# Decoder block on eight cores: one share for the down weights' last quarter, another z order, engine queues set anew

## Chip, cores and metric

The kernel runs on the 8 cores of one Trainium2 chip, each core with its own rows of x and a full copy of the weights; the cores don't talk to each other. The metric is the device time in microseconds of the slowest core. PE is the matrix engine, DVE the vector engine, ACT the scalar engine, POOL the general one, SP the queue that issues most transfers.

## The reference

Per token row (256 rows a core, D = 512), with every norm without weights:

```python
x = x + tanh(g_xattn) * einsum(fp8(layernorm(x)), fp8_128x128(ctx))   # fp8: block scales of 128
h = layernorm(x)
h_bitlinear(x, w): xq = 8-bit absmax(fwht(x)); wq = clip(round(w / mean|w|), -1, 1) * mean|w|; return xq @ wq.T
x = x + tanh(g_ffn) * h_bitlinear(silu(h_bitlinear(h, w_gate)) * h_bitlinear(h, w_up), w_down)
```

w_gate and w_up are 2048 x 512, w_down is 512 x 2048. The scale of a weight needs the sum of all its magnitudes before any of it can be rounded. fwht is the normalised Walsh-Hadamard transform of a row.

## The kernel before

A core holds its 256 tokens as T = 2 tiles of 128 partitions, and each of the three weights (m = 0 gate, 1 up, 2 down) as four quarters of 128 x 2048 in `raw`. SP issues x, ctx, the Hadamard matrix and then the twelve quarters of 1 MB in order. Everything else is written out by hand: each engine has a list of calls, executed in that order, and semaphores between them.

- **Head.** x is centred and scaled to fp8 codes (`x_scaled`, `x_step`, `x_up`, `x_codes`), ctx likewise (`ctx_turned` and `ctx_spread` on PE find the block steps for two quarters of ctx at a time, h = 0, 1). `transpose_x(t)` (L1154) turns the codes, ACT copies them (`keep_xT`, L484), and `attend(t, k)` (L1165) makes four accumulating products per tile. `keep_warm(n)` (L1132) issues n products of ones into an unused bank; one product leaves two records in the profile.
- **Weights.** `w_abs(m, i)` (ACT L475, DVE L993) sums the magnitudes of share i. A weight has five shares, as the last quarter is cut into two halves. `w_spread(m)` (PE L1145) adds them over the partitions, `w_scale(m)` (DVE) makes mean and reciprocal, `w_round(m, i)` (ACT L480, POOL L386, DVE L798) rounds a piece to int16 and `w_clamp` (POOL L391, DVE L803) makes it ternary. `SUMMED_BY` and `ROUNDED_BY` say which engine takes which.
- **First sum and rotation.** `first_sum(t)` (DVE L809) adds the attention, `second_statistics` and POOL's `second_rsqrt` make the norm, the row is turned and rotated by the Hadamard matrix in two parts, hi (ACT L538) and lo (DVE L832), `row_scale` makes its step and `quant` (ACT L543) its codes. `first_output(t)` puts the sum into the output tile; `OUTPUT_BY` names its engine.
- **Gate and up.** For each of eight (tile, group of 512) s: `gate(s)`, `up(s)` (PE L1209), `silu(s)` (ACT L554), `times_up(s)` (DVE L862), `transpose_a(s)` (PE L1136), `high_part(s)` (ACT L561), `low_part(s)` (DVE L869), `transform(s)` (PE). The transform over the groups is finished by sums and differences (`pair`, `cross`, `last_bit`) on DVE and POOL.
- **Down.** Each tile's row maximum gives `second_scale`; `round_z(n)` rounds group n (`Z_ROUNDED_BY`), `transpose_z(n)` turns it, `keep_zqT(n)` copies it (ACT L575, L577; `Z_TURNED_KEPT_BY`), and `down(step, i)` (PE L1276) multiplies the i-th group of `Z_ORDER` by its part of the down weight. Step 0 is tile 0, steps 1 and 2 the halves of tile 1. `final_half` (DVE L987) scales and adds, and SP stores it.

`BANKS` lists the uses of PE's eight result banks in PE's order; each use waits until the one before it in that bank has been read.

Of the kernel before, what the change touches and what calls it, by code (L numbers as in the profile page):

```python
# [10 lines left out]
ALU = mybir.AluOpType  # L11
ACT = mybir.ActivationFunctionType
AX_X = mybir.AxisListType.X
# [20 lines left out]
OUTPUT_BY = ("dve", "pool")  # L34
# [3 lines left out]
Z_ROUNDED_BY = ("pool", "act", "act", "pool", "act", "dve", "act", "pool")  # L38
Z_TURNED_KEPT_BY = ("act", "act", "act", "act", "act", "act", "act", "act")
# [10 lines left out]
def gated_cross_block(nc, inputs, gates, w_gate, w_up, w_down, hadamard, identity, out):  # L50
# [21 lines left out]
    with es:  # L72
# [139 lines left out]
        Z_ORDER = [3, 2, 1, 0, 4, 6, 5, 7]  # L212
# [3 lines left out]
        def turn(s):  # L216
# [3 lines left out]
        BANKS = (("gate", 0, 1), ("gate", 3, 2), ("gate", 2, 3), ("gate", 1, 4), ("up", 0, 1), ("up", 1, 2), ("turn", 0, 4),  # L220
                 ("gate", 4, 3), ("turn", 1, 2), ("up", 2, 1), ("had", 0, 5), ("up", 3, 3), ("turn", 2, 4), ("had", 1, 6),
                 ("turn", 3, 1), ("had", 2, 7), ("up", 4, 2), ("had", 3, 5), ("gate", 5, 3), ("gate", 6, 4), ("turn", 4, 2),
                 ("up", 5, 1), ("gate", 7, 3), ("turn", 5, 1), ("up", 6, 4), ("had", 4, 6), ("turn", 6, 2), ("up", 7, 3),
                 ("had", 5, 7), ("turn", 7, 1), ("had", 6, 5), ("had", 7, 6), ("z", 3, 4), ("z", 2, 2), ("z", 1, 3),
                 ("down", 0, 7), ("z", 0, 4), ("z", 4, 1), ("z", 6, 2), ("down", 1, 5), ("down", 2, 6), ("z", 5, 3),
                 ("z", 7, 4))
# [113 lines left out]
        def _(pool):  # L340
# [100 lines left out]
            signed(7, 10, 2)  # L441
            signed(0, 4, 1)
            signed(4, 6, 1)
            signed(6, 10, 2)
# [15 lines left out]
            w_clamp(2, 2)  # L460
            round_z(3)
            w_clamp(2, 3)
            round_z(0)
# [4 lines left out]
        def _(act):  # L468
# [143 lines left out]
            first_total(0)  # L612
            centred(0)
            first_total(1)
# [3 lines left out]
            gates_limited()  # L618
            x_scaled(0)
            x_step(0)  # L620
            ctx_scaled(0)
            ctx_step(0)
            ctx_step(1)
            ctx_scaled(2)
            ctx_step(2)
            x_scaled(1)
# [17 lines left out]
            quant(1)  # L644
            w_round(1, 3)
            silu(0)
            silu(3)
            silu(2)
            silu(1)
            w_round(1, 4)  # L650
            keep_xqT(1)
            high_part(0)
            w_round(1, 7)
            silu(4)
            high_part(1)
            w_abs(2, 1)
            high_part(2)
            w_abs(2, 4)
            high_part(3)
            w_abs(2, 3)  # L660
            w_abs(2, 0)
            w_abs(2, 2)
            silu(5)
            silu(6)
            high_part(4)
            identity_narrowed()
            silu(7)
            high_part(5)
            w_round(2, 1)
            w_round(2, 2)  # L670
            high_part(6)
            keep_y(4)
# [728 lines left out]
```

## Time and profile before

| | before |
|---|---|
| median of 2 runs | 85.2 us (84.91 to 85.49) |
| profiled execution | 84.29 us, span 82.5 us on core 0 |
| spans of the eight cores | 81.4 to 82.5 us |
| busy, core 0: PE, DVE, ACT, POOL | 66.2, 66.9, 67.7, 49.2 us |

The span runs from the first to the last instruction of a core. A timeline row gives a start, the time that the row covers, the engine, the line and the operation, how many instructions it merges, and in brackets the idle time ahead of it with what ended it. An instruction's time reaches over the start of the next on its engine, so a queue advances a little faster than the sum of the times.

### The profile page before, as it was taken

What the parts mean: (1) busy time and instruction counts of PE and PEld (TensorE: products, weight loads), DVE (VectorE), ACT (ScalarE), POOL (GpSimd) and SP (SyncE); (2) the same over time, 40 slices, a digit from 0 to 9 for tenths busy, and PEclk for the clock granted to TensorE, in tenths of its full rate; (3) what the DMA queues carried; (4) which work ended last, traced back from release to release, by engine and by line L of the source; (5) the groups of instructions that cost most, each with busy time, mean ns of one, the idle gap of its engine ahead of it and who ended that gap; (6) DMA issues with size and microseconds to landing.
All of it is one profiled execution on the core that took longest, in us unless ns stands there. A gap on an engine that the chain in (4) does not pass through costs nothing.

```text
span 82.5 us, 1228 instructions; the slowest of 8 cores (81.4 to 82.5 us)
## 1 busy us (share of the span) xinstructions
PE 66.2 (80%) x348; PEld 45.5 (55%) x348; DVE 66.9 (81%) x153; ACT 67.7 (82%) x109; POOL 49.2 (60%) x70
## 2 busy tenths in 40 slices
PE   3600245789999998997999999999998899699950
PEld 3400034688464436884455778756386687447840
DVE  2035899999994979969999998999999999789540
ACT  1587697997992897997997999999999999995500
POOL 4002468999995899999009100944999949921100
PEclk9999999999999888889999999999999999999999
DMA  0967999999999989999999500000000000000133
GB/s 0 300 149 230 338 338 298 326 342 369 334 342 302 334 326 381 318 346 342 350 350 334 203 0 0 0 8 0 0 0 0 0 0 0 0 0 4 33 102 127
DMA packets 3465, 14.89 MB, mean 181 GB/s; under 512 B 386, under 2 KB 1154, under 8 KB 1922
## 3 DMA queue, kind: packets, MB, share of 16 engines
q1 hardware_dynamic: 3312, 14.75, 54.9%
q8 instruction: 3, 0.05, 0.3%
q10 hardware_dynamic: 146, 0.07, 0.3%
q14 instruction: 4, 0.03, 0.1%
HBM read 14.29 MB, written 0.52 MB: 180 GB/s over the span
## 4 chain that ended last, share of the span: by engine, by line
PE 36%; ACT 26%; DVE 16%; issue 9%; DMA 8%; SPq 1%; DVEq 0%; ACTq 0%
ACT ternary L475 13%; PE bank L1165 10%; PE bank L1276 8%; DMA ctx_sb<-own_dram 8%; PE bank L1209 6%; ACT ternary L480 4%; PE bank L1154 4%; ACT hi L561 3%; PE bank L1136 3%; DVE cols L914 3%; ACT raw L584 2%; PE bank L1132 2%; PE bank L1263 1%; ACT stage L554 1%; DVE x_sb L987 1%
## 5 line engine op out<-in xcount | busy, mean ns | idle before, releaser
L475 ACT ACTIVATE ternary<-raw 128x2048 bf16<-128x2048 f32 (+1 forms) x12 | 19.4, 1628 | 0.0
L1209 PE MATMUL bank<-ternary,xqT 128*128 128x512 bf16 x64 | 15.7, 380 | 0.0
L391 POOL TENSOR_SCALAR ternary<-ternary 128x2048 bf16<-128x2048 int16 (+1 forms) x6 | 10.9, 1823 | 5.7 <-DVE ternary L798 4.3
L480 ACT ACTIVATE ternary<-raw,cols 128x2048 int16<-128x2048 f32 (+1 forms) x7 | 11.3, 1633 | 1.8 <-DVE cols L790 1.8
L386 POOL TENSOR_SCALAR ternary<-raw,cols 128x2048 int16<-128x2048 f32 (+1 forms) x5 | 9.0, 1812 | 1.2 <-DVE cols L790 1.2
L1165 PE MATMUL bank<-ctx_sb,stage 128*128 128x512 f32 x16 | 8.8, 693 | 0.0
L1209 PEld LDWEIGHTS bank<-ternary,xqT 128*128 128x128 bf16 x64 | 5.8, 97 | 5.3 <-DVE ternary L803 0.4
L1276 PE MATMUL bank<-ternary,raw 128*128 128x256 bf16 (+1 forms) x48 | 7.9, 308 | 0.8 <-ACT raw L575 0.8
L1132 PE MATMUL bank<-ones 128*128 128x128 f32 x30 | 6.9, 403 | 1.3 <-DVE cam L695 1.3
L373 POOL TENSOR_SCALAR ctx_sb<-ctx_sb,cols 128x128 f32<-128x128 f32 x16 | 7.6, 493 | 0.0
L1172 PE MATMUL bank<-had_w,hi 128*128 128x256 f32 x24 | 6.8, 317 | 0.2
L1132 PEld LDWEIGHTS bank<-ones 128*128 128x128 f32 x30 | 6.1, 299 | 1.4 <-DVE cam L695 1.3
L1136 PE MATMUL bank<-ident,a_sb 128*128 128x128 f32 x40 | 6.2, 278 | 0.5 <-DVE a_sb L862 0.3
L411 POOL TENSOR_TENSOR raw<-raw 128x256 f32<-128x256 f32 x4 | 2.9, 736 | 6.1 <-DVE raw L882 6.0
L1117 PE MATMUL bank<-ident,cam 128*128 128x128 f32 x2 | 0.9, 461 | 6.8 <-DVE cam L705 6.8
L418 POOL TENSOR_TENSOR raw<-raw 128x512 f32<-128x512 f32 x3 | 4.8, 1598 | 2.4 <-DVE raw L891 2.4
L1136 PEld LDWEIGHTS bank<-ident,a_sb 128*128 128x128 f32 x40 | 4.6, 140 | 2.6 <-DVE a_sb L862 1.8
L1173 PE MATMUL bank<-had_w,lo 128*128 128x256 f32 x24 | 6.0, 281 | 0.0
L1276 PEld LDWEIGHTS bank<-ternary,raw 128*128 128x128 bf16 x48 | 4.4, 98 | 2.5 <-DVE raw L882 1.0
L869 DVE TENSOR_TENSOR lo<-bank,hi 128x512 fp32r<-128x512 f32 x8 | 5.4, 682 | 0.4 <-ACT hi L561 0.2
L862 DVE TENSOR_TENSOR a_sb<-bank,stage 128x512 f32<-128x512 f32 x8 | 5.5, 683 | 0.1
L882 DVE TENSOR_TENSOR raw<-raw,bank 128x512 f32<-128x512 f32 x8 | 5.3, 682 | 0.1
(129 smaller groups left out, 164.6 us busy)
## 6 DMA issues: line engine op xcount, KB each, us to landing
raw<-w_gate_dram SPq DMA_DIRECT2D x4, 1024.0 KB, 14.3
raw<-w_up_dram SPq DMA_DIRECT2D x4, 1024.0 KB, 24.2
raw<-w_down_dram SPq DMA_DIRECT2D x4, 1024.0 KB, 32.2
ctx_sb<-own_dram SPq DMA_DIRECT2D x4, 256.0 KB, 6.4
x_sb<-own_dram SPq DMA_DIRECT2D x2, 256.0 KB, 3.4
out_dram<-x_sb SPq DMA_DIRECT2D x4, 128.0 KB, 2.2
ident<-identity_dram ACTq DMA_DIRECT2D x1, 64.0 KB, 3.5
had<-hadamard_dram SPq DMA_DIRECT2D x1, 64.0 KB, 7.3
```

Of the source, the lines that this page charges most:

```text
L373: last = pool.tensor_scalar(ctx_sb[:, at:at + P], ctx_sb[:, at:at + P], cdq[:, KB * k + n:KB * k + n + 1], 0.0, ALU.mult, ALU.add)
L386: pool.tensor_scalar(piece(quotient, m, i), piece(raw, m, i), winv[:, m:m + 1], 0.0, ALU.mult, ALU.add).then_inc(rounded["gpsimd"][m], 1)
L391: pool.tensor_scalar(piece(ternary, m, i), piece(quotient, m, i), 1.0, -1.0, ALU.min, ALU.max).then_inc(ternary_done[m][i], 1)
L475: act.activation(share(ternary, m, i), share(raw, m, i), ACT.Abs, accum_out=wpart[:, SHARES * m + i:SHARES * m + i + 1]).then_inc(summed[" ...
L480: act.activation(piece(quotient, m, i), piece(raw, m, i), ACT.Copy, scale=winv[:, m:m + 1]).then_inc(rounded["scalar"][m], 1)
L1132: pe.matmul(bank[7][:, 0:P], ones[:, :], ones[:, :], start=True, stop=True)
L1136: last = pe.transpose(dst[:, P * k:P * (k + 1)], src[:, P * k:P * (k + 1)], ident[:, :])
L1165: last = pe.matmul(bank[3 + t][:, :], xT[:, t, P * k:P * (k + 1)], ctx_sb[:, D * k:D * (k + 1)], start=(k == 0), stop=(k == KB - 1))
L1172: pe.matmul(dst, hi[:, s, P * i:P * (i + 1)], had_w[:, window:window + n, :], start=first, stop=False)
L1173: return pe.matmul(dst, lo[:, s, P * i:P * (i + 1)], had_w[:, window:window + n, :], start=False, stop=last)
L1209: last = pe.matmul(dst[:, :], xqT[:, k, P * t:P * (t + 1)], ternary[:, m, at:at + D], start=(k == 0), stop=(k == KB - 1))
L1276: last = pe.matmul(bank_of("down", step)[:, 0:size], zqT[:, t, P * o:P * (o + 1)], ternary[:, 2, at:at + size], start=(i == 0 and o % 4 == ...
```

## The change

It does five things.

1. The down weight has four shares: its last quarter is summed by one `w_abs` of 2048 columns on ACT in place of two of 1024. `share`, `w_sum` and `w_spread` take the number of shares from `SUMMED_BY[m]`.
2. Tile 0's z groups go in the order 2, 0, 1, 3 instead of 3, 2, 1, 0; group 2 is rounded by POOL and group 0 by ACT, each the other way before. Group 5 of tile 1 is copied by DVE instead of ACT.
3. Piece 1 of the gate weight is rounded by DVE instead of POOL, piece 1 of the up weight by POOL instead of DVE.
4. Tile 0's `first_output` goes from DVE to POOL, tile 1's from POOL to DVE, where it stands at the end.
5. The lists of all four engines, and with them `BANKS`, get another order. Among it: `keep_warm` stands before `ctx_turned(1)` (3) and behind `attend(0, 0)` (4) instead of before `transpose_x(0)` (4), before `attend(0, 0)` (3) and before `transpose_codes(0)` (4); ACT copies x tile 1 before it sums the last gate share; PE's `w_spread(2)` stands ahead of `transpose_a(4)`.

The diff, cut to its core (the rest moves calls by a place or two in the same way):

```diff
-OUTPUT_BY = ("dve", "pool")
+OUTPUT_BY = ("pool", "dve")
-Z_ROUNDED_BY = ("pool", "act", "act", "pool", "act", "dve", "act", "pool")
-Z_TURNED_KEPT_BY = ("act", "act", "act", "act", "act", "act", "act", "act")
+Z_ROUNDED_BY = ("act", "act", "pool", "pool", "act", "dve", "act", "pool")
+Z_TURNED_KEPT_BY = ("act", "act", "act", "act", "act", "dve", "act", "act")
 SUMMED_BY = (("vector", "scalar", "scalar", "scalar", "vector"),
              ("scalar", "scalar", "scalar", "vector", "scalar"),
-             ("scalar", "scalar", "scalar", "scalar", "scalar"))
-ROUNDED_BY = (("scalar", "gpsimd", "gpsimd", "gpsimd"),
-              ("vector", "vector", "vector", "scalar", "scalar", "gpsimd", "vector", "scalar"),
+             ("scalar", "scalar", "scalar", "scalar"))
+ROUNDED_BY = (("scalar", "vector", "gpsimd", "gpsimd"),
+              ("vector", "gpsimd", "vector", "scalar", "scalar", "gpsimd", "vector", "scalar"),
...
-            first, size = (QW * i, QW) if i < QUARTERS - 1 else (QW * (QUARTERS - 1) + half * (i - QUARTERS + 1), half)
+            whole = i < QUARTERS - 1 or len(SUMMED_BY[m]) == QUARTERS
+            first, size = (QW * i, QW) if whole else (QW * (QUARTERS - 1) + half * (i - QUARTERS + 1), half)
...
-        Z_ORDER = [3, 2, 1, 0, 4, 6, 5, 7]
+        Z_ORDER = [2, 0, 1, 3, 4, 6, 5, 7]
...
@@ POOL @@
-            w_round(0, 1)
             second_rsqrt(0)
-            w_round(0, 2)
+            w_clamp(0, 1)
+            second_rsqrt(1)
+            first_output(0)
             w_round(0, 3)
-            second_rsqrt(1)
-            w_clamp(0, 1)
             w_clamp(0, 3)
-            first_output(1)
+            w_round(1, 1)
             w_clamp(1, 6)
...
@@ ACT @@
             w_abs(0, 1)
+            gates_kept()
             w_abs(0, 2)
-            gates_kept()
+            keep_xT(1)
             w_abs(0, 3)
-            keep_xT(1)
             w_round(0, 0)
             w_abs(1, 0)
             high_h2(0)
+            w_abs(1, 1)
             high_h2(1)
-            w_abs(1, 1)
...
@@ DVE @@
             w_scale(0)
-            gate_constant()
+            w_round(0, 1)
             first_sum(0)
             second_statistics(0)
-            first_output(0)
+            first_sum(1)
             w_clamp(0, 0)
-            first_sum(1)
+            low_h2(0)
             second_statistics(1)
-            low_h2(0)
-            low_h2(1)
+            gate_constant()
             w_clamp(0, 2)
             row_maximum(0)
+            low_h2(1)
             row_scale(0)
...
             z_codes(7)
+            keep_zqT(5)
             final_half(0, 0)
+            final_scale(1)
+            first_output(1)
             final_half(0, 1)
-            final_scale(1)
...
@@ PE @@
             ctx_spread(0)
+            keep_warm(3)
             ctx_turned(1)
             ctx_spread(1)
+            gates_spread_out()
+            transpose_x(0)
+            attend(0, 0)
             keep_warm(4)
-            transpose_x(0)
-            gates_spread_out()
-            keep_warm(3)
-            attend(0, 0)
             attend(0, 1)
...
-            keep_warm(4)
             transpose_codes(0)
...
-            transpose_a(4)
             up(5)
             w_spread(2)
+            transpose_a(4)
+            transpose_a(5)
             gate(7)
-            transpose_a(5)
             up(6)
```

## Rows read from the trace of the kernel before

**Rows 1.** The chain of waits, core 0: start us, us, what; its down products.

```profile
70.86 1.02 PE bank L1276 x4
...
77.41 1.76 PE bank L1276 x16
```

**Rows 2.** Timeline of PE, core 0, head: start us, us, what.

```profile
10.51 0.60 PE L1122 MATMUL bank<-cols,ones 128*128 128x8 f32 x2 [0.88 <-DVE cols L770]
12.10 0.48 PE L1117 MATMUL bank<-ident,cam 128*128 128x128 f32 x1 [0.98 <-DVE cam L705]
...
16.91 2.08 PE L1154 MATMUL bank<-ternary,stage 128*128 128x128 f32 x8 [0.83 <-DVE stage L740]
...
19.43 1.65 PE L1132 MATMUL bank<-ones 128*128 128x128 f32 x6
20.87 2.80 PE L1165 MATMUL bank<-ctx_sb,stage 128*128 128x512 f32 x4
23.51 1.05 PE L1154 MATMUL bank<-ternary,stage 128*128 128x128 f32 x8
...
26.12 0.28 PE L1145 MATMUL bank<-cols,ones 128*128 128x5 f32 x2
26.26 4.16 PE L1165 MATMUL bank<-ctx_sb,stage 128*128 128x512 f32 x8
```

**Rows 3.** Timeline of ACT, core 0.

```profile
19.02 0.60 ACT L484 ACTIVATE stage<-bank 128x512 f32<-128x512 f32 x1 [0.47 <-PE bank L1154]
...
27.02 2.00 ACT L480 ACTIVATE ternary<-raw,cols 128x2048 int16<-128x2048 f32 x1 [1.83 <-DVE cols L790]
...
32.05 0.60 ACT L538 ACTIVATE hi<-bank 128x512 fp32r<-128x512 f32 x1 [0.47 <-PE bank L1136]
...
36.33 0.68 ACT L543 ACTIVATE a_sb<-bank,cols 128x511 f32<-128x511 f32 x1
...
38.96 0.69 ACT L543 ACTIVATE a_sb<-bank,cols 128x511 f32<-128x511 f32 x1 [0.43 <-DVE cols L847]
...
45.09 0.60 ACT L561 ACTIVATE hi<-bank 128x512 fp32r<-128x512 f32 x1 [0.57 <-PE bank L1136]
...
51.56 1.08 ACT L475 ACTIVATE ternary<-raw 128x1024 bf16<-128x1024 f32 x1
...
52.60 1.93 ACT L475 ACTIVATE ternary<-raw 128x2048 bf16<-128x2048 f32 x1
...
58.01 0.35 ACT L599 ACTIVATE ident<-ident 128x128 bf16<-128x128 f32 x1
```

**Rows 4.** Timeline of DVE, core 0.

```profile
26.95 0.74 DVE L809 SCALAR_TENSOR_TENSOR x_c<-bank,cols,x_c 128x512 f32<-128x512 f32 x1
...
28.76 0.58 DVE L816 TENSOR_SCALAR x_sb<-x_c,cols 128x512 f32<-128x512 f32 x1
...
41.20 0.75 DVE L798 TENSOR_SCALAR ternary<-raw,cols 128x1024 int16<-128x1024 f32 x1
...
79.30 0.89 DVE L987 SCALAR_TENSOR_TENSOR x_sb<-bank,cols,x_sb 128x256 f32<-128x256 f32 x2 [1.46 <-PE bank L1276]
```

**Rows 5.** Timeline of POOL, core 0.

```profile
27.09 1.97 POOL L386 TENSOR_SCALAR ternary<-raw,cols 128x2048 int16<-128x2048 f32 x1 [1.21 <-DVE cols L790]
...
66.15 0.69 POOL L427 TENSOR_SCALAR raw<-raw,cols 128x512 f32<-128x512 f32 x1
68.21 2.23 POOL L391 TENSOR_SCALAR ternary<-ternary 128x2048 bf16<-128x2048 int16 x1 [1.37 <-ACT ternary L480]
70.43 1.12 POOL L427 TENSOR_SCALAR raw<-raw,cols 128x512 f32<-128x512 f32 x1
```

**Rows 6.** The spans of the cores.

```profile
core 0: 82.5 us, clock 0.979
...
core 2: 81.4 us, clock 0.979
```

**Rows 7.** Timeline of PE, core 2, two attention rows.

```profile
20.36 2.13 PE L1165 MATMUL bank<-ctx_sb,stage 128*128 128x512 f32 x4
...
25.08 3.91 PE L1165 MATMUL bank<-ctx_sb,stage 128*128 128x512 f32 x8
```

**Rows 8.** Timeline of PE, core 6, the same first row.

```profile
20.49 3.28 PE L1165 MATMUL bank<-ctx_sb,stage 128*128 128x512 f32 x4
```

More of the change, by code:

```diff
@@ L219, in gated_cross_block @@
         GATES = (0, 3, 2, 1, 4, 5, 6, 7)
[L220 to L226, printed above, removed]
+        BANKS = (("gate", 0, 1), ("gate", 3, 2), ("gate", 2, 3), ("gate", 1, 4), ("up", 0, 1), ("up", 1, 2), ("gate", 4, 3),
+                 ("turn", 0, 4), ("turn", 1, 2), ("up", 2, 1), ("up", 3, 3), ("had", 0, 5), ("turn", 2, 4), ("turn", 3, 1),
+                 ("had", 1, 6), ("had", 2, 7), ("up", 4, 2), ("had", 3, 5), ("gate", 5, 3), ("gate", 6, 4), ("up", 5, 1),
+                 ("turn", 4, 2), ("turn", 5, 1), ("gate", 7, 3), ("up", 6, 4), ("had", 4, 6), ("up", 7, 3), ("turn", 6, 2),
+                 ("had", 5, 7), ("turn", 7, 1), ("had", 6, 5), ("had", 7, 6), ("z", 2, 4), ("z", 0, 2), ("z", 1, 3), ("down", 0, 7),
+                 ("z", 3, 4), ("z", 4, 1), ("z", 6, 2), ("down", 2, 6), ("down", 1, 5), ("z", 5, 3), ("z", 7, 4))
         BANK_OF = {(kind, n): number for kind, n, number in BANKS}
@@ L460, in _ @@
             w_clamp(2, 2)
+            round_z(2)
+            w_clamp(2, 3)
             round_z(3)
-            w_clamp(2, 3)
-            round_z(0)
             last_bit(1, 0)
@@ L643, in _ @@
             keep_xqT(0)
-            quant(1)
             w_round(1, 3)
             silu(0)
+            w_round(1, 4)
+            quant(1)
             silu(3)
             silu(2)
+            keep_xqT(1)
             silu(1)
-            w_round(1, 4)
-            keep_xqT(1)
-            high_part(0)
             w_round(1, 7)
             silu(4)
+            high_part(0)
             high_part(1)
@@ L657, in _ @@
             high_part(2)
-            w_abs(2, 4)
             high_part(3)
             w_abs(2, 3)
+            w_abs(2, 2)
             w_abs(2, 0)
-            w_abs(2, 2)
             silu(5)
+            high_part(4)
             silu(6)
-            high_part(4)
-            identity_narrowed()
+            high_part(5)
             silu(7)
-            high_part(5)
             w_round(2, 1)
+            keep_y(4)
             w_round(2, 2)
             high_part(6)
-            keep_y(4)
-            round_z(2)
+            round_z(0)
             high_part(7)
@@ L679, in _ @@
             magnitude(2, 1)
+            keep_zqT(2)
+            magnitude(3, 1)
+            keep_zqT(0)
+            keep_zqT(1)
             keep_zqT(3)
-            magnitude(3, 1)
-            keep_zqT(2)
-            keep_zqT(1)
-            keep_zqT(0)
             round_z(4)
@@ L688, in _ @@
             keep_zqT(6)
-            keep_zqT(5)
             keep_zqT(7)
@@ L781, in w_sum @@
                 dve.wait_ge(wspread_done, m + 1)
-                dve.tensor_reduce(wsum[:, m:m + 1], tiny_w[:, SHARES * m:SHARES * (m + 1)], AX_X, ALU.add).then_inc(wsum_done, 1)
+                own = slice(SHARES * m, SHARES * m + len(SUMMED_BY[m]))
+                dve.tensor_reduce(wsum[:, m:m + 1], tiny_w[:, own], AX_X, ALU.add).then_inc(wsum_done, 1)
             def w_mean(m):
@@ L1009, in _ @@
             x_step(1)
+            ctx_up(0)
             ctx_scale(1)
-            ctx_up(0)
             x_up(0)
@@ L1144, in w_spread @@
                 pe.wait_ge(*((gates_made, 1), (wsum_done, 1), (wsum_done, 2))[m])
-                pe.matmul(tiny_w[:, SHARES * m:SHARES * (m + 1)], ones[:, :], wpart[:, SHARES * m:SHARES * (m + 1)],
+                own = slice(SHARES * m, SHARES * m + len(SUMMED_BY[m]))
+                pe.matmul(tiny_w[:, own], ones[:, :], wpart[:, own],
                           start=True, stop=True).then_inc(wspread_done, 1)
@@ L1315, in _ @@
             up(1)
+            gate(4)
             transpose_a(0)
-            gate(4)
             transpose_a(1)
             up(2)
+            up(3)
             transform(0)
-            up(3)
             transpose_a(2)
+            transpose_a(3)
             transform(1)
-            transpose_a(3)
             transform(2)
@@ L1354, in _ @@
             transpose_z(6)
+            down(2, 0)
             down(1, 0)
-            down(2, 0)
             transpose_z(5)
+            down(1, 1)
+            transpose_z(7)
             down(2, 1)
-            transpose_z(7)
-            down(1, 1)
+            down(1, 2)
             down(2, 2)
-            down(1, 2)
             down(1, 3)
```

49 lines of the change are left out of this document (25 added, 24 removed).

## The prediction, made before the change was run

> **What bounds the kernel now.** I read the page first, then the chain of waits in order of time, then the timelines of the four compute engines, then the spans of all cores. PE, DVE and ACT are each busy for about four fifths of the span, so no share says by itself what an edit is worth; the stages do. In the head the chain runs over DVE and then, from 16.91 us, over PE without a gap: turning x, warm-up products on `ones`, the attention [rows 2]. From about 32 to 70 us it is mostly ACT, whose timeline has only four waits over 0.4 us after 24 us: 1.83 us before 27.02, 0.47 before 32.05, 0.43 before 38.96 and 0.57 before 45.09 [rows 3]. From 70.86 to 79.17 us PE runs the down products without a gap [rows 1]. The end therefore moves with the moment at which ACT has kept the first turned z group. An edit pays if it shortens PE's head or ACT's middle.
>
> The sum is made against the profiled execution: span 82.5 us, 84.29 us in all, so 1.8 us lie around the span. The median of the runs is 85.2; I add the change of span to that.
>
> **The head.** Three warm-up products now stand between `ctx_spread(0)` and `ctx_turned(1)`. Six of their records (two to a product) fill 19.43 to 20.87 us, 0.48 us a product [rows 2]. `ctx_spread(0)` starts at 10.51 and lets go of PE at about 11.0, so PE is free again at 11.0 + 3 x 0.48 = 12.45, where `ctx_turned(1)` started at 12.10: 0.35 us late. DVE's chain for the second half of ctx waits for it, and x step 1, the ups and the codes are queued behind it; DVE reaches `x_codes(0)` 0.35 late. x is turned from 17.26 to 19.34 instead of 16.91 to 18.99.
>
> The gate spread and the three warm-ups that stood before `attend(0, 0)` are gone from there, but it also needs ACT's copy of xT, 0.60 us, begun 0.03 us after the turning [rows 3]: 19.34 + 0.03 + 0.60, with a hand-over, is 20.1. It started at 20.87, so 0.77 is gained, and a PE gap of 0.75 us appears. Then four warm-ups follow in front of `attend(0, 1)`. TensorE still runs at its lower level of 1.2 GHz here: eight turning records take 2.08 us at 16.91 and 1.05 at 23.51, and the four attention records from 20.87 took 2.80 in all, so the level rose to 2.4 GHz at about 22.5 [rows 2]. In microseconds of the lower level, the work from 20.87 to the weight sum at 26.12 is 1.63 + 2 x 3.62 = 8.87; four warm-ups make it 10.79. If the rise comes only 0.35 later (22.85), 2.75 of it is done by then, and the rest takes 8.04 / 2 = 4.02: PE reaches `w_spread(0)` at 26.87.
>
> ACT is later still, because `keep_xT(1)` now stands ahead of `w_abs(0, 3)`. By the same count x tile 1 is turned at 25.15 (1.63 + 2 x 1.9 + 1.92 = 7.35, less 2.75, halved, from 22.85); then the copy, 0.60, and a share of 1024 columns, 1.08 [rows 3], give 26.85, and a hand-over to PE 27.07. The row stood at 26.12: **+0.95 us** on the first weight scale. It also pushes `attend(1, *)`, which ends at 31.4 instead of 30.42 [rows 2].
>
> **DVE and POOL.** `w_round(0, 1)` goes from POOL (1.97 us, [rows 5]) to DVE, where 1024 columns advance the queue by about 0.66 us (0.75 with its end), so 2048 take 1.35 [rows 4]. It stands in front of `first_sum(0)`, which came right after the scale at 26.95, and now comes at 29.35. First sum and statistics took from 26.95 to 28.76, 1.8 us [rows 4], so they now end at 31.15: this is hidden by the attention of tile 1 (31.4) with 0.25 us to spare; with that cover gone every microsecond counts. POOL's lane loses one pass and gains the tile 0 output (0.69, as [rows 5] for one of that size), but its second square root waits for the statistics of tile 1, near 34.4 (31.4, a first sum, a clamp, a low part, 1.1 of statistics). Behind it come the root, 0.7, the output, 0.69, and two passes of 1.97: `w_clamp(0, 3)` ends near 39.7, and `gate(3)` wants it near 40. I cost this at nothing; if it is late, PE and `silu(3)` wait as long. `w_round(1, 1)` on POOL is hidden by the four gates. So is `gate_constant` on DVE, 0.1 us, moved to a later place.
>
> **The middle on ACT.** The 0.47 wait before the second hi copy is closed, since `w_abs(1, 1)` is put in between: -0.47. In exchange `quant(0)` finds its scale late, as `second_statistics(1)`, `w_clamp(0, 2)` and `low_h2(1)` now stand ahead of `row_scale(0)` on DVE and all of them start 0.95 late. From 31.4 DVE has the first sum 0.65, two clamps 1.3, two low parts 1.2, statistics 1.1, row maximum 0.6 and some 0.9 of short ones: 37.2. ACT is there at 36.33 [rows 3] + 0.95 - 0.47 = 36.8; with the hand-over +0.5. `row_scale(1)` is behind the weight scale instead of ahead of it: -0.3. That leaves the second weight scale 0.65 late, near 40.1 (0.95 - 0.47 + 0.5 - 0.3); the first rounding by it stood at 39.54, right behind `quant(1)` [rows 3]. Up to the first down share ACT's queue is the same but for two things: `quant(1)`, 0.6, now comes behind the scale, and the 0.57 wait is closed by having other work first. They cancel; ACT is some 0.65 late at that share.
>
> **The share.** Two shares of 1024 (1.08 each) become one of 2048 (1.93): -0.2 us [rows 3]; its sum and spread have four columns rather than five, nothing. The identity copy leaves the busy part: it takes 0.35 [rows 3], of which the queue advances by about 0.2: -0.2; in the head ACT has waits to hold it. The four down shares still end one after another on ACT, and `w_spread(2)` on PE waits for them. It is now ahead of `transpose_a(4)`, so PE's queue behind it (both turnings, `gate(7)`, `up(6)`) stands. The turning comes a hand-over (0.35), the spread (0.15) and its own 0.45 after the last share, and `silu(5)` covers 0.57 of that: `high_part(4)` waits +0.4. `gate(7)` behind `transpose_a(5)` makes `silu(7)` wait: +0.2. Small waits that shift with this give another -0.15.
>
> **The tail.** The z order costs the same count of work on each engine (ACT still rounds two groups of tile 0, POOL two). `down(0, 0)` had needed POOL's last clamp (68.21 to 70.44, [rows 5]) as well as ACT's copy; now the copy alone sets it. That removes a tie and no time, as ACT's place for the copy is the same. `keep_zqT(5)` and `first_output(1)` on DVE (0.6 each) fall into the 1.46 us in which DVE waited for PE before 79.30 [rows 4]: nothing, but it fills that gap to within 0.3 us, beyond which each tenth would reach the end. The output stores keep their order in SP's queue.
>
> Sum: 0.95 - 0.47 + 0.5 - 0.3 - 0.2 - 0.2 + 0.4 + 0.2 - 0.15 = **+0.7 us**. Span 83.2, that execution 85.0, median 85.9. The bounds of the parts without a row (the waits of the middle) are -0.4 and +0.6, so 85.5 to 86.5 for this case.
>
> A check from rows: the cores differ in this very stretch. On core 2 the four records took 2.13 instead of 2.80, its last eight attention records end at 28.99 instead of 30.42, and its span is 81.4 instead of 82.5 [rows 2, 6, 7]. Of 1.43 us in the head 1.1 arrive at the end, three quarters. Three quarters of 0.95 is the same 0.7.
>
> **Rivals.**
> - *The clock rises later.* What PE does before the rise changes: the four warm-ups ahead of the turning go, and the gap of 0.75 us falls in the middle of what used to be unbroken work. On core 2 the rise came early in the first attention product, on core 6 only in the last of the four records (3.28 us) [rows 7, 8]; so it does move by 2 us and more, and the slowest core has a late one. If only work behind the gap leads to it, it moves with `attend(0, 0)` rather than with the turning, 2.85 us later, to 25.7. Then 5.6 of the 10.79 are done at the lower level, the rest takes 2.6, and `w_spread(0)` starts at 28.3, 1.4 later than in my sum. Three quarters to all of it arrive: +1.75 to +2.1, median 87.0 to 87.3, the other side of 2%. Against it: the gates' small products were a near-gap too. Chance 0.25.
> - *DVE and POOL block each other.* `w_round(0, 1)` and POOL's `w_round(0, 2)` now start together at the first scale. A POOL pass of 0.69 took 1.12 beside DVE's reduction of two inputs [rows 5], so they do hinder each other. If DVE had to wait for POOL's 1.97, less the 0.3 in hand, three quarters of 1.7 arrive: another 1.25, median 87.1. I expect DVE to be first by 0.1 us, and POOL has room. Chance 0.07. The Trainium skill (SBUF — State Buffer, section Who interferes with whom) says that whichever of the two starts first holds the shared port pair for the whole instruction and the other fully blocks; the longer POOL row agrees in sign, and by that rule this pair is serial.
> - *The orders save more than the head costs.* The two closed waits (0.47, 0.57), the share and the identity are 1.4 us. If the late warm-ups fall in PE time that waits anyway and neither `quant(0)` nor `high_part(4)` is late, this remains less some tenths: -1.0, median 84.2. Chance 0.20 within 2%. To pass 2% (1.7 us) the 1.83 wait before the first scale has to shrink too, against the +0.95; 0.08, near 83.3.
> - The rest, 0.40, is the forecast.
>
> **Numbers.** A measurement of this kernel can tell about 2% from no change: 83.5 to 86.9. Faster 0.08, as above. Slower: two thirds of the clock case, half of the blocking case, and 0.04 from the forecast's upper end, 0.25. Same 0.67. The range, 84.1 to 87.4, takes in both bounds of the forecast, most of the saving case and the clock case, and leaves the rest.
>
> **What would show it.** In the changed profile: `ctx_turned(1)` 0.35 after its old time; attention beginning near 20.1 behind a gap; `w_spread(0)` and so ACT's first rounding near 28.0 rather than 27.02; no wait before the second hi copy; winv of the up weights near 40.1; ACT's first down share 0.65 later than before; the first down product near 71.5 with the tail as long as now, 8.3. If attention starts late or its first records are all long, it is the clock. If the first rounding starts at or before 27.0, my head is wrong and the saving case holds. If DVE stands idle while POOL rounds at 28, it is the port.

## The result, and the profile after

The changed kernel takes **86.9 us** (median of 11 runs, 86.5 to 88.9) where the kernel before took 85.05 (median of 10, 84.6 to 86.3): a ratio of **1.0216, 95% interval 1.0172 to 1.026**. The profiled execution took 86.84 us; its spans are 83.5 to 85.0. The kernel is slower beyond its interval; whether by more than 2% the interval leaves open. Some executions of every kernel come out slower, with a lower granted clock on one half of the chip, and where medians below have a number of runs in brackets, these executions are left out. The forecast of 85.9 is short by 1.0 us. The time lies in the range, but next to where the rival "the clock rises later" had put it (87.0 to 87.3).

The page of the changed kernel, its busy times: every engine is as busy as before to within 1.2 us, in a span that is 2.5 us longer.

```profile
PE 66.5 (78%) x340; PEld 44.4 (52%) x340; DVE 68.1 (80%) x154; ACT 66.7 (79%) x106; POOL 50.0 (59%) x70
```

Timeline of PE, core 0, the head. It answers to [rows 2].

```profile
12.15 0.42 PE L1117 MATMUL bank<-ident,cam 128*128 128x128 f32 x1
...
16.65 2.08 PE L1155 MATMUL bank<-ternary,stage 128*128 128x128 f32 x8 [2.13 <-DVE stage L738]
19.50 2.05 PE L1166 MATMUL bank<-ctx_sb,stage 128*128 128x512 f32 x2 [0.78 <-ACT stage L484]
21.34 1.91 PE L1132 MATMUL bank<-ones 128*128 128x128 f32 x8
23.05 1.91 PE L1166 MATMUL bank<-ctx_sb,stage 128*128 128x512 f32 x2
24.75 1.31 PE L1155 MATMUL bank<-ternary,stage 128*128 128x128 f32 x8
25.90 1.88 PE L1166 MATMUL bank<-ctx_sb,stage 128*128 128x512 f32 x4
27.79 0.39 PE L1146 MATMUL bank<-cols,ones 128*128 128x5 f32 x2
```

The gap of 0.78 us before `attend(0, 0)` is there. All four warm-ups (eight records, 1.91) and both products of `attend(0, 1)` (1.91) run at the rate of the 1.2 GHz level, where before the level rose inside the first attention block. It rises now within the turning of tile 1, at about 25. `w_spread(0)`, 9.21 us after the turning's start before, comes 11.14 after it.

Timelines of ACT, DVE and POOL, core 0, against [rows 3 to 5].

```profile
28.80 2.00 ACT L480 ACTIVATE ternary<-raw,cols 128x2048 int16<-128x2048 f32 x1 [1.06 <-DVE cols L789]
...
37.83 0.69 ACT L543 ACTIVATE a_sb<-bank,cols 128x511 f32<-128x511 f32 x1 [0.38 <-DVE cols L846]
...
40.62 1.15 ACT L480 ACTIVATE ternary<-raw,cols 128x1024 int16<-128x1024 f32 x1 [0.57 <-DVE cols L789]
...
51.13 1.09 ACT L561 ACTIVATE hi<-bank 128x512 fp32r<-128x512 f32 x2 [0.23 <-PE bank L1136]
...
58.86 0.60 ACT L561 ACTIVATE hi<-bank 128x512 fp32r<-128x512 f32 x1 [0.39 <-PE bank L1136]
...
60.92 0.69 ACT L554 ACTIVATE stage<-bank,cols 128x512 f32<-128x512 f32 x1 [0.27 <-PE bank L1210]
```

```profile
28.80 1.29 DVE L797 TENSOR_SCALAR ternary<-raw,cols 128x2048 int16<-128x2048 f32 x1
...
76.66 0.49 DVE L945 TENSOR_SCALAR ctx_sb<-raw,cols 128x512 int16<-128x512 f32 x1 [0.28 <-issue]
...
81.31 0.89 DVE L986 SCALAR_TENSOR_TENSOR x_sb<-bank,cols,x_sb 128x256 f32<-128x256 f32 x2 [0.74 <-PE bank L1277]
```

```profile
28.86 3.06 POOL L386 TENSOR_SCALAR ternary<-raw,cols 128x2048 int16<-128x2048 f32 x1 [3.92 <-DVE cols L789]
```

ACT starts its first rounding 1.78 us late. The wait before the second hi copy [rows 3] is closed. New are waits of 0.38 us before `quant(0)` and of 0.57 us before the first rounding of the up weights. DVE rounds 2048 columns in 1.29 us, started 0.06 ahead of POOL, and POOL's pass takes 3.06 instead of 1.97 [rows 5]. The last pair of `final_half` starts at 81.31, 2.01 later than before [rows 4].

**Where the time is.** From the same three timelines of all eight cores I took three stretches: from the start of x's turning to `w_spread(0)`, from ACT's first rounding to its first zqT copy, and from there to the last `final_half`. Medians of the cores, with the lowest and highest in brackets:

| us | turning to first weight sum | rounding to zqT copy | zqT copy to last final_half |
|---|---|---|---|
| before | 8.83 (8.45 to 9.69) | 42.99 (42.52 to 43.18) | 9.15 (9.12 to 9.17) |
| after | 10.45 (9.85 to 11.14) | 43.00 (42.97 to 43.01) | 9.50 (9.50 to 9.51) |

By the medians the head has lost 1.6 us (0.9 to 2.6 core by core), the end 0.35 on every core alike, and the middle has gained nothing.

The middle needs a second look, as its cores aren't alike before. The clock line of the two pages (core 0; 40 slices, in tenths of full speed), first before, then after:

```profile
PEclk9999999999999888889999999999999999999999
PEclk9999999999999998889999999999999999999999
```

Before, the granted clock of TensorE was 0.81 on cores 0 to 3 from about 27 to 37 us, and 1.00 on cores 4 to 7. Timeline of ACT before, core 4, over the same two operations that wait 0.47 and 0.43 us on core 0 [rows 3]:

```profile
30.48 1.25 ACT L538 ACTIVATE hi<-bank 128x512 fp32r<-128x512 f32 x2
...
37.72 0.69 ACT L543 ACTIVATE a_sb<-bank,cols 128x511 f32<-128x511 f32 x1
```

Neither waits there, nor on cores 6 and 7. On cores 4 to 7 the middle took 42.55 us before (median) and takes 42.99 now: the change costs 0.44 us in it. On cores 0 to 3, with the lower clock, it had taken 43.11 and takes 43.01. After the change their clock is again 0.81, from about 32 to 39 us, but there it delays ACT by nothing.

### The profile page after: what moved, and what is told of

It reads as the page before. It is cut to its first block, busy times and chain, and to the rows that moved or that the text cites. A ratio compares the mean times of both kernels' runs of the same rounds, so it can differ in the third digit from the quotient of the medians.

```text
span 85.0 us, 1210 instructions; the slowest of 8 cores (83.5 to 85.0 us)
## 1 busy us (share of the span) xinstructions
PE 66.5 (78%) x340; PEld 44.4 (52%) x340; DVE 68.1 (80%) x154; ACT 66.7 (79%) x106; POOL 50.0 (59%) x70
## 4 chain that ended last, share of the span: by engine, by line
PE 40%; ACT 24%; DVE 15%; issue 9%; DMA 6%; SPq 1%; POOL 1%; DVEq 0%; ACTq 0%; POOLq 0%
PE bank L1210 11%; ACT ternary L475 9%; PE bank L1277 8%; PE bank L1166 6%; DMA ctx_sb<-own_dram 6%; ACT ternary L480 6%; PE bank L1155 4%; PE bank L1132 4%; PE bank L1136 3%; ACT hi L561 2%; PE bank L1264 2%; ACT raw L584 2%; DVE lo L831 2%; ACT raw L568 1%; DVE ternary L802 1%
## 5 line engine op out<-in xcount | busy, mean ns | idle before, releaser
L1210 PE MATMUL bank<-ternary,xqT 128*128 128x512 bf16 x64 | 15.2, 380 | 0.1
L386 POOL TENSOR_SCALAR ternary<-raw,cols 128x2048 int16<-128x2048 f32 (+1 forms) x5 | 10.4, 2084 | 3.9 <-DVE cols L789 3.9
L1166 PE MATMUL bank<-ctx_sb,stage 128*128 128x512 f32 x16 | 9.5, 723 | 0.8 <-ACT stage L484 0.8
L1132 PE MATMUL bank<-ones 128*128 128x128 f32 x22 | 5.6, 435 | 1.3 <-DVE cam L693 1.3
L1132 PEld LDWEIGHTS bank<-ones 128*128 128x128 f32 x22 | 5.1, 332 | 2.3 <-DVE cam L693 1.3
L802 DVE TENSOR_SCALAR ternary<-ternary 128x1024 bf16<-128x1024 int16 (+1 forms) x10 | 5.5, 555 | 0.2 <-POOL ternary L386 0.2
L418 POOL TENSOR_TENSOR raw<-raw 128x512 f32<-128x512 f32 x3 | 4.2, 1427 | 2.3 <-DVE raw L890 2.3
L554 ACT ACTIVATE stage<-bank,cols 128x512 f32<-128x512 f32 x8 | 5.4, 684 | 0.3 <-PE bank L1210 0.3
```

The lines of the kernel that those rows point to most:

```text
L386: pool.tensor_scalar(piece(quotient, m, i), piece(raw, m, i), winv[:, m:m + 1], 0.0, ALU.mult, ALU.add).then_inc(rounded["gpsimd"][m], 1)
L802: dve.tensor_scalar(piece(ternary, m, i), piece(quotient, m, i), 1.0, -1.0, ALU.min, ALU.max).then_inc(ternary_done[m][i], 1)
L1132: pe.matmul(bank[7][:, 0:P], ones[:, :], ones[:, :], start=True, stop=True)
L1166: last = pe.matmul(bank[3 + t][:, :], xT[:, t, P * k:P * (k + 1)], ctx_sb[:, D * k:D * (k + 1)], start=(k == 0), stop=(k == KB - 1))
L1210: last = pe.matmul(dst[:, :], xqT[:, k, P * t:P * (t + 1)], ternary[:, m, at:at + D], start=(k == 0), stop=(k == KB - 1))
```

## The experiments

Every kernel ran beside the kernel before on the same chip: e1 to e4 shared one, e5 to e8 a second, e9 to e12 a third. The ratios are not the quotients of these medians; where none is given, the runs were too few for one. The stretches are cut by the rule above. The middle one is the median of those cores whose granted clock was above 0.98 in the mean, as the others can take longer: 44.01 against 43.00 us in e3, where two cores ran at 0.81 for some 15 us.

| | median of all | median (runs) | turning to first weight sum | rounding to zqT copy | zqT copy to last |
|---|---|---|---|---|---|
| before, beside e1 to e4 | 85.65 | 85.58 (1) | | | |
| e1 after, old head | 86.76 | 86.46 (1) | 8.73 | 43.59 | 9.51 |
| e2 before, new head | 87.27 | 87.12 (1) | 10.30 | 42.61 | 9.16 |
| e3 after, no four | 86.31 | 86.23 (3) | 9.98 | 43.00 | 9.51 |
| e4 after, gap filled | 86.03 | 85.81 (2) | 8.81 | 42.99 | 9.49 |
| before, beside e5 to e8 | 85.86 | 85.78 (4) | | | |
| e5 e1 less one warm-up call | 86.82 | 86.82 (2) | 9.39 | 43.00 | 9.51 |
| e6 e4, share first | 85.86 | 85.79 (5) | 8.65 | 43.01 | 9.51 |
| e7 before, share and identity | 87.01 | 87.33 (2) | 8.97 | 43.83 | 9.12 |
| e8 after again | 88.29 | 88.25 (1) | 10.74 | 43.00 | 9.49 |
| before, beside e9 to e12 | 86.26 | 85.41 (10) | | | |
| e9 before, third head | 86.24 | 84.86 (5) | 8.33 | 42.95 | 9.16 |
| e10 after, third head | 86.64 | 85.85 (6) | 8.58 | 43.00 | 9.52 |
| e11 e10, five shares | 87.54 | 87.44 (5) | 8.58 | 44.74 | 9.49 |
| e12 e10, DVE shifted | 86.44 | 85.72 (5) | 8.63 | 43.01 | 9.14 |

**e1 and e2: the head exchanged.** PE's order up to the codes as before in the kernel after, and the reverse.

```diff
 # e2, on the kernel before
             ctx_spread(0)
+            keep_warm(3)
             ctx_turned(1)
             ctx_spread(1)
-            keep_warm(4)
-            transpose_x(0)
             gates_spread_out()
-            keep_warm(3)
+            transpose_x(0)
             attend(0, 0)
+            keep_warm(4)
             attend(0, 1)
 ...
-            keep_warm(4)
             transpose_codes(0)
```

> The changed kernel with PE's head put back as it was before: four warm-up products ahead of transpose_x(0), the gate spread and three more behind it, four ahead of transpose_codes(0); all other orders stay changed. If the late rise of TensorE's clock together with the warm-up work is the cause, attention starts near 20.9 us, the clock rises within its first four records on every core, the first weight scale stands at 27.1 to 27.3 (ACT's xT copy is still ahead of its last gate share), and the time falls by 1.2 to 1.8 us from the changed kernel's 86.9, to 85.1 to 85.7. If the ACT and DVE orders cost the time, it stays above 86.5.

> The kernel before with only PE's head of the changed kernel: three warm-up products ahead of ctx_turned(1), the gate spread ahead of transpose_x(0), four products behind attend(0, 0), none ahead of transpose_codes(0). Clock and warm-up theory: the gap ahead of attend(0, 0) appears, its two records and the eight warm-up records run at the lower level, w_spread(0) stands 1.2 to 1.8 us later than before, and 1.0 to 1.6 us arrive at the end: 86.1 to 86.7. Orders theory: within 0.4 us of the kernel before.

Timeline of PE, e2, core 2:

```profile
20.06 2.05 PE L1165 MATMUL bank<-ctx_sb,stage 128*128 128x512 f32 x2 [0.78 <-ACT stage L484]
21.90 1.92 PE L1132 MATMUL bank<-ones 128*128 128x128 f32 x8
23.61 1.43 PE L1165 MATMUL bank<-ctx_sb,stage 128*128 128x512 f32 x2
```

e2 took 87.12, 1.54 us over before (87.27 and 1.62 by all runs), by PE's order in the head alone: the same gap, the same long records behind it. Its head is 1.47 us longer and its other stretches are those of before, so the head's loss arrives whole. e1 took 86.46: the old head brings the first stretch back to 8.73, but 0.9 us over before remain, from one execution each. Its middle is 0.6 us longer than that of the change, since `keep_warm(4)` ahead of the codes now delays ACT's xqT copies (core 6: it waits 0.23 and 0.30 us for PE there; core 0, where the granted clock was 0.81 at that time, 0.62 and 1.27). So e1 alone doesn't price the rest.

**e3 and e4: warm-up work or the gap?** e3 takes the four warm-ups out; e4 keeps four, but puts two into the gap.

```diff
 # e3
             attend(0, 0)
-            keep_warm(4)
             attend(0, 1)
 # e4
             transpose_x(0)
+            keep_warm(2)
             attend(0, 0)
-            keep_warm(4)
+            keep_warm(2)
             attend(0, 1)
```

> The changed kernel without the four warm-up products behind attend(0, 0); the gap ahead of it stays. These products took 1.71 us on PE's chain. If they cost what they take, w_spread(0) comes 1.5 to 1.7 us sooner and the time falls by about 1.2 us. If the rise of the clock is bound to the end of the gap and not to the amount of work, the rise stays near 24.5 to 25 us and the work that was behind it (attend(0, 1), x tile 1, attend(0, 2)) now runs at the lower level, so only half of it comes back: w_spread(0) 0.8 us sooner, the time 0.6 us lower, near 86.3.

> The changed kernel with the same number of warm-up products, two of the four moved into the gap of 0.78 us between transpose_x(0) and attend(0, 0), two left behind it. Work theory: PE's chain has the same products and attend(0, 0) starts 0.1 to 0.2 later, so w_spread(0) moves by 0.8 us at most (the two products that now lie in the gap). Clock theory: the gap is what made the rise late, so the rise comes 2 to 3.4 us sooner, near 22 to 23 us, which gives another 1.0 to 1.5: w_spread(0) near 26.0 to 26.4, the first weight scale bound by ACT's last gate share, the time down by 1.0 to 1.5, near 85.6.

Timeline of PE, e3, core 0:

```profile
19.35 3.75 PE L1166 MATMUL bank<-ctx_sb,stage 128*128 128x512 f32 x4 [0.78 <-ACT stage L484]
22.89 1.92 PE L1155 MATMUL bank<-ternary,stage 128*128 128x128 f32 x8
24.60 1.94 PE L1166 MATMUL bank<-ctx_sb,stage 128*128 128x512 f32 x4
26.53 0.39 PE L1146 MATMUL bank<-cols,ones 128*128 128x5 f32 x2
```

Timeline of PE, e4, core 5:

```profile
16.81 2.08 PE L1155 MATMUL bank<-ternary,stage 128*128 128x128 f32 x8 [2.13 <-DVE stage L738]
18.67 1.06 PE L1132 MATMUL bank<-ones 128*128 128x128 f32 x4
19.66 2.05 PE L1166 MATMUL bank<-ctx_sb,stage 128*128 128x512 f32 x2
21.50 1.06 PE L1132 MATMUL bank<-ones 128*128 128x128 f32 x4
22.35 1.08 PE L1166 MATMUL bank<-ctx_sb,stage 128*128 128x512 f32 x2
```

Without the four, nearly all of tile 0's attention and the turning behind it (1.92 for eight records that take 1.05 at 2.4 GHz) are slow: the rise still comes long after the gap's end, and only 0.5 us of the head comes back. The time is 86.23, 0.65 over before on its chip. With the gap filled and as many warm-ups as in the change, the second attention block is fast at 22.35, the first starts 2.85 us after the turning as in the change, and the head is 8.81, that of before. Over the cores the rise comes between 19.5 and 22.4 us, in the change between 23 and 25. The time is 85.81, 0.23 over before on its chip, again from few runs.

Two things differ between e4 and the change: the rise, and two products that now lie in idle time. Taking out all four products gave 0.5 us in e3, so these two can give no more than that; the other 1.1 of the 1.6 us are the earlier rise. Both come from the gap.

**e5 and e8: what is left with the old head, and the change once more, on one chip.** e5 is e1 without `keep_warm(4)` ahead of the codes; e8 is the change unaltered.

```diff
             rotate_low(1)
-            keep_warm(4)
             transpose_codes(0)
```

> The changed kernel with PE's head as before up to attend(0, 1), but without the four warm-up products ahead of transpose_codes(0), which e1 had put back and which stood on PE's chain there (1.0 us). If the head explains the loss, this falls to within 0.5 us of the kernel before and lies 1.2 to 1.5 us under the changed kernel run beside it. If the other orders carry about half of it, as e1 suggests at first sight, it stays 1.0 us over the kernel before.

> The changed kernel unaltered, as the mark for the others on this chip: 1.7 to 2.2 us over the kernel before.

e5: 86.82, ratio 1.0155 (0.9946 to 1.0365), and its middle is 43.00 again. e8: 88.25 in one execution, 2.47 over before. Of the change's loss on this chip 1.4 us go with the old head and some 1.0 stays, though e5 has a wide interval. That 1.0 isn't all the rest of the change: e5's head is still 0.56 longer than that of before, though e1's, with the same order on PE, is not (8.73). The rise of the clock scatters by that much from one profile to the next. Another 0.35 is the end.

**e6: the first fill with the share ahead.** e6 is e4 with ACT's last gate share ahead of its copy of x tile 1; the edit against e4:

```diff
             w_abs(0, 2)
-            keep_xT(1)
             w_abs(0, 3)
+            keep_xT(1)
             w_round(0, 0)
```

> e4 (two of the four warm-up products in the gap) with ACT's last gate share ahead of its copy of x tile 1, as before. In e4 the share ended at 26.0 us while PE was there at 26.04, and the weight scale waited for ACT: if that order costs what I forecast, w_spread(0) now starts when PE arrives and DVE's scale comes 0.2 to 0.3 us sooner; the copy comes 1 us later, but attend(1, 0) wants it only then. Time 0.2 us under e4; the rival is that the copy delays attend(1, 0) by as much and nothing is left.

e6: 85.79, ratio 1.002 (0.9943 to 1.0097). Against e8 on the same chip the weight sum stands 2.09 us nearer to the turning (8.65 against 10.74), and the time is 2.46 lower, with a single execution of e8. What the head loses arrives whole, not to three quarters. What the share's place is worth e6 hardly shows: its head is 0.16 us shorter than e4's, which ran on another chip.

**e7: share and identity alone, on the kernel before.**

```diff
-             ("scalar", "scalar", "scalar", "scalar", "scalar"))
+             ("scalar", "scalar", "scalar", "scalar"))
 ...
             gates_limited()
+            identity_narrowed()
             x_scaled(0)
 ...
             high_part(2)
-            w_abs(2, 4)
             high_part(3)
```

> The kernel before with two parts of the change alone: the down weights' last quarter as one share, and ACT's identity copy moved from its busy middle to the head behind gates_limited. By the rows 0.2 us each leave ACT's chain and nothing is added: 0.3 to 0.4 us faster than before, 85.2. If ACT's middle waits for PE or DVE at these places, no difference.

(The cut lines also make the sum and its spread over the partitions count four shares.) e7: 87.33, ratio 1.0215 (1.0001 to 1.0429). Less work on ACT, and about 1.5 us slower; the middle is 1.3 us longer. ACT of e7, core 0:

```profile
46.43 1.92 ACT L476 ACTIVATE ternary<-raw 128x2048 bf16<-128x2048 f32 x1
...
49.67 0.60 ACT L562 ACTIVATE hi<-bank 128x512 fp32r<-128x512 f32 x1 [0.74 <-PE bank L1137]
...
55.85 1.25 ACT L555 ACTIVATE stage<-bank,cols 128x512 f32<-128x512 f32 x2
...
64.39 0.73 ACT L594 ACTIVATE raw<-raw,cols 128x512 f32<-128x512 f32 x1 [0.81 <-DVE cols L936]
```

Two waits have opened. The half share used to fill the time in which `high_part(3)` waits for PE, so ACT goes from the first down share to `silu(5)` in 9.42 us; core 0 before took 8.72 (47.67 to 56.39). And ACT waits 0.81 us for the scale of `square_2(0)` from DVE. That is a matter of the memory port that DVE and POOL share; both engines on the same core:

```profile
57.67 1.53 DVE L909 TENSOR_TENSOR raw<-raw 128x512 f32<-128x512 f32 x1
```

```profile
L419 POOL TENSOR_TENSOR raw<-raw x2: 1262/1520/1777, 55.7 to 57.4; 128x512 f32<-128x512 f32 x2
```

(The last is the view by line: shortest, median, longest in ns, then the first and the last start.) POOL's second sum started at 57.4, DVE's operation 0.3 us behind it, and DVE took 1.53 us. In the kernel before the same operation took 0.71 on core 0: there it started at 58.52, ahead of POOL's, which began at 58.6 and took over 1.7. The rows of the other seven cores are the same in both kernels. The share and the identity copy weren't tried one without the other.

**e9 and e10: another head, in both kernels.** The gates go ahead of the turning, four warm-ups before it and two behind it. e10 has this head in the changed kernel, and ACT's last gate share ahead of its copy of x tile 1, as e6.

```diff
 # e9, on the kernel before
             ctx_spread(1)
+            gates_spread_out()
             keep_warm(4)
             transpose_x(0)
-            gates_spread_out()
-            keep_warm(3)
+            keep_warm(2)
             attend(0, 0)
```

> The kernel before, PE's head alone rewritten: the gate spread moves ahead of the four warm-up products, and between transpose_x(0) and attend(0, 0) stand two products (0.96 us, inside ACT's copy) in place of the spread and three. Attention starts 0.8 us sooner with PE never idle. If PE's chain in the head goes to the end one for one, as e6 against e8 showed (2.2 us of head, 2.4 us of time), w_spread(0) comes at 25.5 instead of 26.1, stopped there by DVE's last gate share at 25.3, and the time falls by 0.5 us. Rival: the rise of the clock moves too and eats it; no change.

> The changed kernel with the same head and ACT's last gate share ahead of its copy of x tile 1. Against e6 the three products ahead of ctx_turned(1) are gone (0.35 us on the path) and the two behind attend(0, 0). If head and orders add, w_spread(0) near 25.5 and 0.3 to 0.6 us faster than the kernel before. If the changed middle costs 0.5 or more, it only reaches the kernel before.

e9: 84.86, ratio 0.995 (0.9868 to 1.0032); e10: 85.85, ratio 1.0087 (1.0015 to 1.016). The heads are the shortest of all, 8.33 and 8.58. But then ACT catches up with its weights; e9, core 2, the worst:

```profile
26.22 2.00 ACT L480 ACTIVATE ternary<-raw,cols 128x2048 int16<-128x2048 f32 x1 [1.18 <-DVE cols L790]
...
34.30 1.91 ACT L475 ACTIVATE ternary<-raw 128x2048 bf16<-128x2048 f32 x1 [1.14 <-DMA raw<-w_up_dram]
```

ACT waits for the transfer of the up weights on five of the eight cores, and the middle of e9 is 0.4 us longer than that of before on cores at full clock (42.55). So most of the 0.5 us by which the head is shorter is given back. By the times it isn't settled whether anything is left, as the interval holds zero.

**e11: the fifth share put back into e10.**

```diff
-             ("scalar", "scalar", "scalar", "scalar"))
+             ("scalar", "scalar", "scalar", "scalar", "scalar"))
 ...
             high_part(2)
+            w_abs(2, 4)
             high_part(3)
```

> e10 with the down weight in five shares again, the half share between ACT's high_part(2) and high_part(3), as before. e7 had shown ACT waiting 0.74 us for PE at the place that the half share had filled, so that one share alone cost time. In the changed order ACT waits 0.2 to 0.5 there. If that wait eats the saving, e11 equals e10 within 0.2 us; if the saving of 0.2 stands, e11 is slower by 0.2; if the merged share costs as in e7, e11 is faster by 0.5 or more.

e11: 87.44, ratio 1.0273 (1.0184 to 1.0361), 1.6 us slower than e10, and its middle is 1.7 us longer. From the first down share to `silu(5)` ACT needs 9.11 us (48.73 to 57.84) against 8.90 in e10 (49.11 to 58.01): the share's own price is 0.2. Most of the rest is again the port. ACT, DVE and POOL of e11, core 2 (the second DVE row fell into a rounding of POOL's, 60.78 to 63.20):

```profile
67.73 0.73 ACT L593 ACTIVATE raw<-raw,cols 128x512 f32<-128x512 f32 x1 [1.32 <-DVE cols L935]
```

```profile
59.67 1.69 DVE L908 TENSOR_TENSOR raw<-raw 128x512 f32<-128x512 f32 x1
...
62.48 1.25 DVE L908 TENSOR_TENSOR raw<-raw 128x512 f32<-128x512 f32 x1
```

```profile
L418 POOL TENSOR_TENSOR raw<-raw x2: 1267/1271/1275, 58.3 to 59.5; 128x512 f32<-128x512 f32 x2
```

The two DVE rows have grown by 1.0 and 0.6 us over the 0.67 to 0.69 that they take in the changed kernel. There, on core 0, DVE started at 59.62 and POOL's second sum at 59.7; here POOL had begun at 59.5 and DVE came at 59.67. The same rows stand on the other cores of either kernel. Which of the two is first, by 0.1 to 0.2 us, goes with 1.3 us of ACT's waiting; no run moves that start and nothing else.

**e12: DVE's instructions shifted.** The stall marked "issue" before `round_z(5)` (76.66 above) has no counterpart before. The word means that the profile names nothing DVE waited for. e12 is e10 with 16 one-column memsets at the start of DVE's list, so that the same instructions stand later in its stream.

```diff
+            for j in range(16):
+                dve.memset(cols[:, 300 + j:301 + j], 0.0)
```

> e10 with 16 one-column memsets to unused columns added at the start of DVE's list, where it waits for x until 4.8 us: no work, only places in its instruction stream. In the changed kernel DVE stands still for 0.28 us ahead of round_z(5) with nothing that the profile names, and PE's tail from the first down product is 0.4 us longer than before. If the stall belongs to a place in the stream, it moves to an earlier instruction, into waits that are there anyway, and the tail shortens by 0.3 us; if it belongs to the instruction or its waits, it stays and nothing changes.

DVE of e10 and of e12, core 4:

```profile
76.33 0.29 DVE L950 CAST ctx_sb<-ctx_sb 128x512 bf16<-128x512 int16 x1
76.88 0.49 DVE L945 TENSOR_SCALAR ctx_sb<-raw,cols 128x512 int16<-128x512 f32 x1 [0.27 <-issue]
```

```profile
77.27 0.29 DVE L952 CAST ctx_sb<-ctx_sb 128x512 bf16<-128x512 int16 x1
77.47 0.48 DVE L947 TENSOR_SCALAR ctx_sb<-raw,cols 128x512 int16<-128x512 f32 x1
```

The stall is gone, and the last stretch goes from 9.52 to 9.14 us, on all eight cores, to what it was before the change. e12 took 85.72, ratio 1.000 (0.9929 to 1.0071). e12 keeps the new z order, so the 0.35 us at the end don't come from it; they go with the place of the instructions in the stream. Not every such stall moves: one of 0.18 us before a `times_up` stands at the same instruction in e10 and e12.

## Why the prediction was right and wrong

**Right.**
- The gap before `attend(0, 0)`: 0.78 us, forecast 0.75. The first turning of ctx was late as said: from its first product to the turning of x 8.00 us went by (8.65 to 16.65), where it had been 7.72 (9.19 to 16.91): +0.28, forecast +0.35. Cores 1, 4 and 5 lost nothing there.
- Three small waits on ACT: 0.38 (forecast 0.5) before `quant(0)`, 0.39 (0.4) before `high_part(4)`, 0.27 (0.2) before `silu(7)`. The wait before the second hi copy is closed.
- DVE's new rounding: 1.29 us (1.35), and it came first at the port, by 0.06 us (forecast 0.1). POOL was held for 3.06 - 1.97 = 1.1 us, nearly the whole of DVE's 1.29, without harm to the path. The condition of the rival, DVE behind POOL, didn't arise at this place. The Trainium skill (SBUF — State Buffer, section Who interferes with whom) has the first of the two hold the port pair and the other fully blocked; the trace agrees here (3.06 us for POOL), and in e7 and e11 with the parts exchanged (1.53 and 1.69 us for DVE).

**Wrong: "if the rise comes only 0.35 later (22.85)".** This is the step that failed. I tied the rise of the clock to the turning, as if a gap of 0.75 us behind it didn't count. It came at about 25 on core 0 (23 to 25 over the cores), with `w_spread(0)` at 27.79; the rival had put them at 25.7 and 28.3, working from the gap's end, and has the mechanism. e4 shows that it is the gap (as many warm-ups, gap closed, head 8.81), e3 that it is not how much work stands behind it, and e2 that the new head alone costs 1.5 us in the kernel before. The term of +0.95 for the first rounding measured +1.78. The rival's own bounds (+1.75 to +2.1) are mixed: the lower is three quarters of its head alone, the upper all of it less the middle's 0.2. My argument against, that the small gate products had been near a gap too, had the rows against it: they left PE no idle time, and the level rose.

**Wrong: the middle's net of -0.2.** By its terms it should have been 0.2 us shorter. On core 0 it is 0.1 shorter, which looks near and is luck: core 0 had the lower clock before. On cores 4 to 7 it is 0.44 longer. Core 4 by its parts, before and after: first rounding to first down share 20.07 and 20.06 us, from there to `silu(5)` 8.72 and 8.91, from there to the zqT copy 13.73 and 14.02.
- The closed waits (-0.47, and the -0.3 for `row_scale(1)`) came from core 0, at a granted clock of 0.81; its first part took 20.65 us. On cores 4, 6 and 7, at full clock, these waits weren't there and had nothing to give. Core 5, which had waited 0.32 us for a transfer, took 43.00 before and 42.98 after.
- The share's -0.2 was a difference of busy times. It measured +0.2 on either core, with a new wait of 0.23 us for PE behind the first share. In the old order the same edit gives +0.7 (e7). The half share had been filling. e11 shows that in the new order five shares are no better: again +0.2, and the port.
- Behind `silu(5)` the terms (-0.2 for the identity copy, +0.4, +0.2, -0.15) add up to +0.25, and +0.29 was measured.

**Wrong: the tail "as long as now".** It is 0.35 us longer, and e12, which removes the stall, removes that. I had looked at the order of the work and its waits only.

**Wrong in size: three quarters of the head's loss arrive.** Two cores of one profile gave that; e2 against before and e6 against e8 give all of it. For a head shorter than before most is given back (e9).

**The sum with the measured terms**, on core 0: turning +0.28 over its own chain's start, which in this execution lay 0.54 earlier; then +1.93 up to the weight sum, +0.11 up to the rounding, -0.10 in the middle and +0.33 in the tail: -0.54 + 0.28 + 1.93 + 0.11 - 0.10 + 0.33 = +2.01, the shift of the last `final_half` from 79.30 to 81.31. The forecast had +0.73 at this point; the head was missed by 0.83, the middle by 0.12 and the tail by 0.33, all in one direction. What follows the last `final_half` took 3.7 us instead of 3.2 in this execution; over the cores of all profiles it takes from 3.2 to 4.8, of either kernel, so I don't count that as the kernel's. The medians differ by 1.85.

**Left open.** At full clock the stretches price the rest of the change at 0.8 us: 0.44 in the middle and 0.35 at the end. By the times it is 0.2 (e4), 0.0 (e6), 0.4 (e10, with a head 0.25 shorter) and 1.0 (e5, with a head 0.56 longer), each from few runs, so its size isn't settled better than that. The z order and the pairs of operations weren't tried singly. Why the granted clock falls to 0.81 on some cores for 7 to 15 us, and when, no run shows. No version beats the kernel before: e9 (0.995) and e12 (1.000) can't be told from it.

## What to carry to other kernels

Don't let a gap open in TensorE's early work and expect warm-up products behind it to make up for it: here 0.78 us of idleness put the rise off by 2.5 us on core 0; two of the four products moved into the gap cured it. Price an edit by the waits of several cores, not by busy time or by the slowest core alone, and look first at the granted clock in the stretch: the two waits that core 0 had at 0.81 weren't there on cores at full clock, so closing them saved those nothing. Work in front of an operation that waits anyway is free, and taking it away saves nothing and moves everything behind it. Where two engines share a port, look up which is first and by how much; at 0.1 us, an edit upstream may turn it round.

## What the runs showed that I had not expected

- The granted clock was 0.81 on two to four neighbouring cores at a time, in the middle of the kernel. A stretch of 8 to 10 us of it went with a middle of the kernel before that was 0.6 us longer (43.11 against 42.55), one of 7 us in the changed kernel with nothing (43.01 against 42.99), and one of some 15 us with 1.0 (44.01 against 43.00 in e3).
- DVE stalls of 0.18 to 0.37 us marked "issue" recur at the same instructions from core to core in the changed kernel and its variants. 16 more instructions ahead took away the one of 0.28 us before `round_z(5)`, worth 0.35 us of the end, and left one of 0.18 where it was. What the engine does in that time the trace doesn't show.
- The blocking between DVE and POOL is not only POOL's trouble: DVE operations of 0.68 us took 1.53 and 1.69 us when POOL had begun 0.2 to 0.3 us earlier, and one took 1.25 that came in the middle of a rounding of POOL's.
- Removing 1.9 us of warm-up work from PE's head (e3) shortened it by only 0.5 us (10.45 to 9.98), as more of the rest then ran at the lower level.
